# A transformer block and a mixture of experts on one core: h and u moved by 64 bytes in SBUF

## The diff under test

The two spacers shrink by 16 floats a partition, 64 bytes. In the MLP b2, xhat, hT, the second buffer of h's parts, u, u's parts and the staging tiles of the next stage's weights come 64 bytes earlier; in the experts u's parts, hT, h's parts, xhat, ys and the small tiles do. Against the weights' parts the moved parts stood at 320 modulo 512 bytes, that is 192 from the next multiple, and now stand at 256. The first buffer of h's parts in the MLP (`pair_hi`, `pair_lo`) stays.

```diff
@@ mlp0_phase
         b1, st, mv, veps, rstd = start.b1, start.st, start.mv, start.veps, start.rstd
-        m.sb("m0_apart", [P, 48])
+        m.sb("m0_apart", [P, 32])
         b2 = m.sb("m0_b2", [P, D])
@@ experts_phase
         uf = g.e_u
-        m.sb("e_apart", [P, 80])
+        m.sb("e_apart", [P, 64])
         u_hi, u_lo = (m.sb("e_u_" + n, [P, RING, GTOK], F32R) for n in ("hi", "lo"))
```

## The computation

```python
# layer 0 (8192 tokens, D = 256, MLP = 1024)
x = x + gate_msa[:, None, :] * _attention(h, padding_mask, ...)
h = _modulate(_layernorm(x), shift_mlp, scale_mlp)
h = gelu(h @ fc1_w.T + fc1_b) @ fc2_w.T + fc2_b
x = x + gate_mlp[:, None, :] * h
# layer 1: attention, then 8 experts, each takes the 1024 tokens with the highest gate
gate = softmax(tok @ Wgate.T)
vals, idx = top_k(gate.T, 8192 // 8)
g = _ln(tok[idx_flat], mlp_g, mlp_b)
y = gelu(einsum('ked,ehd->keh', g, fc1s) + b1s)
y = einsum('keh,edh->ked', y, fc2s) + b2s
tok = tok.at[idx_flat].add(y * w)
```

## The kernel as it stood

| what | us |
|---|---|
| median of three runs | 2414.26 |
| the profiled execution, its own time | 2413.18 |
| its span | 2411.4 |
| PE (TensorE matmul) busy | 2304.7 (96%) |
| PEld (weight load) busy | 2045.4 (85%) |
| DVE (VectorE) busy | 1985.5 (82%) |
| ACT (ScalarE) busy | 1472.6 (61%) |
| PE busy of 368.0 us in the MLP, 450 to 818 us | 368.00 |
| PE busy of 355.0 us in the experts, 2036 to 2391 us | 354.86 |

### Its profile

One profiled execution on the slowest core, in us unless ns is written; L12 is line 12 of the kernel. 1 busy time (PEld: TensorE's weight loads), 2 busy tenths in 40 slices (PEclk: granted clock), 3 DMA queues, 4 the chain that ended last, 5 costly groups with the idle time before them and its releaser, 6 DMA issues. The chain is left out here.

```text
span 2411.4 us, 67189 instructions
## 1 busy us (share of the span) xinstructions
PE 2304.7 (96%) x24912; PEld 2045.4 (85%) x24912; DVE 1985.5 (82%) x3836; ACT 1472.6 (61%) x2915; POOL 1035.6 (43%) x941
## 2 busy tenths in 40 slices
PE   7999999999999899999999999999999828999998
PEld 6888888799999788888888888888888717999997
DVE  7999999776676799999999999999999868666763
ACT  6999998766666455555555555555555444556553
POOL 5888888300000144444434343434343304445544
PEclk9999999999999999999999999999999956999999
DMA  4111110111010100000000000000000022344333
GB/s 147 40 43 39 44 39 27 47 34 30 24 33 24 36 15 18 13 17 13 17 13 17 13 17 13 17 13 17 14 16 17 15 62 72 86 100 89 92 58 36
DMA packets 78720, 89.21 MB, mean 37 GB/s; under 512 B 18480, under 2 KB 72496, under 8 KB 76080
## 3 DMA queue, kind: packets, MB, share of 16 engines
q1 hardware_dynamic: 66352, 71.10, 9.5%
q0 software_dynamic: 12288, 17.05, 4.3%
HBM read 62.42 MB, written 25.69 MB: 37 GB/s over the span
## 5 line engine op out<-in xcount | busy, mean ns | idle before, releaser
L1290 POOL TENSOR_TENSOR a_rq<-a_vq,minus_half 128x8 f32<-128x8 f32 x256 | 417.5, 1640 | 97.9 <-DVE a_vq L1314 97.9
L1233 ACT ACTIVATE a_sq<-a_bqk 128x512 f32<-128x512 f32 x256 | 152.8, 597 | 404.9 <-PE a_bqk L133 402.4
L1285 POOL TENSOR_TENSOR a_rstd<-a_veps,minus_half 128x1 f32<-128x1 f32 x63 | 34.7, 551 | 564.1 <-DVE a_veps L1361 564.1
L131 PE MATMUL a_bqk<-wqk_hi,a_h_lo 128*128 128x512 f32 x512 | 207.5, 405 | 3.3 <-DVE a_h_lo L1330 3.3
L133 PE MATMUL a_bqk<-wqk_hi,a_h_hi 128*128 128x512 f32 x512 | 201.1, 393 | 0.0
L132 PE MATMUL a_bqk<-wqk_lo,a_h_hi 128*128 128x512 f32 x512 | 201.0, 393 | 0.0
L1306 DVE TENSOR_TENSOR a_qk<-a_bqk,a_rq 128x512 f32<-128x512 f32 x256 | 176.1, 688 | 29.6 <-POOL a_rq L1290 29.4
L2127 DVE TENSOR_TENSOR e_u_lo<-e_u,e_u_hi 128x512 fp32r<-128x512 f32 x124 | 85.7, 691 | 112.2 <-ACT e_u_hi L2005 112.2
L1298 DVE TENSOR_REDUCE a_ss<-a_sq 128x8 f32<-128x512 f32 x256 | 173.9, 679 | 2.7 <-ACT a_sq L1233 1.0
L2000 ACT ACTIVATE e_u<-e_bu,e_b 128x512 f32<-128x512 f32 x128 | 88.1, 688 | 142.3 <-PE e_bu L133 141.1
L131 PE MATMUL a_bb<-w_parts,a_o_lo 128*128 128x256 f32 x512 | 161.3, 315 | 0.5 <-DVE a_o_lo L1404 0.5
(11 more groups left out here) (372 smaller groups left out, 8055.5 us busy)
## 6 DMA issues: line engine op xcount, KB each, us to landing
a_qk<-gates_of_rows SPq DMA_DIRECT2D x32, 256.0 KB, 4.2
tokens<-a_xs SPq DMA_DIRECT2D x64, 128.0 KB, 1.7
out<-a_xs SPq DMA_DIRECT2D x64, 128.0 KB, 1.7
e_w<-in_fc1s SPq DMA_DIRECT2D x8, 1024.0 KB, 5.2
e_w<-in_fc2s SPq DMA_DIRECT2D x8, 1024.0 KB, 4.8
a_gate<-gates_of_rows SPq DMA_DIRECT2D x122, 64.0 KB, 2.5
X<-in_x SPq DMA_DIRECT2D x56, 128.0 KB, 2.1
wst<-in_qkv_w SPq DMA_DIRECT2D x16, 128.0 KB, 2.4
```

What stands on the lines that cost most here:

```text
L131: tensor.matmul(to, w_lo, x_hi, start=start, stop=False)
L1233: nc.scalar.activation(sq[:, n * BK:(n + 1) * BK], b_qk[:, n * BK:(n + 1) * BK], ACT.Square).then_inc(s["sq"], 1)
L1290: nc.gpsimd.tensor_tensor(rq[:, 8 * n:8 * n + 8], vq[:, 8 * n:8 * n + 8], g.mhalf[:, 0:8], ALU.pow).then_inc(s["rq"], 1)
```

## Timing with the edit

The edit cost 0.69% of the run time.

| | us |
|---|---|
| kernel before, median of 4 runs (2411.61 to 2414.67) | 2413.48 |
| kernel after, median of 4 runs (2426.89 to 2432.5) | 2428.28 |
| ratio | 1.0069, 95% interval 1.0056 to 1.0082 |

A forecast was written before the change was run, and what follows sets the result against it. TensorE was taken to be busy throughout both stages at full clock, so only the matmul-to-matmul distance counted. 6144 units of 256 columns at 0 ns change each summed to 0, giving 2414 us, range 2404 to 2421.

The forecast's parts named there:

- What bounds the stages: MLP and experts: TensorE busy throughout at its full granted clock, so only the distance between matmuls can move the end.
- Places 320 and 256 cost the same where both can be read: MLP and experts at 320 against attention at 256: 115 ns per 256 columns in all, so 0 ns change.
- have no twin at 256: Down matmuls, u loaded and w2 streamed: no matmuls of their kind at 256 to read a spacing from.
- The sensitivity: Both stages, 6144 units of 256 columns: one nanosecond a unit would be 6.1 us, 0.25%.
- The way to a slower end: All 3072 down matmuls at 117 ns instead of 115 on average: about 6 us more, 2420 us; chance of slower 0.17.
- Half of the MLP's h parts stay where they are anyway: MLP: the pair buffers, half of h's parts, are not moved by the change; no size of its own.

## Review

### Why the prediction was wrong

A block here is six up matmuls (128x128 of w1 loaded, 512 columns of h streamed) and twelve down matmuls (128x128 of u loaded, 256 columns of w2 streamed); the MLP and the experts have 128 each. The weights' parts are w1 and w2.

The main cause of the 15 us: with u's and h's parts at 256 instead of 320 bytes (modulo 512) from the weights' parts, the down matmuls of both stages lose their fast spacing. Twelve of them take 1.441 us in the MLP and 1.449 us in the experts instead of 1.394 us, in 128 blocks each, which is 12 to 13 us; the up matmuls add about 4 us (1.398 and 1.383 us for six instead of 1.375). With u's parts alone moved the kernel took 2430.39 us against 2411.53 us, with h's parts alone 2420.2 us (in the MLP one of their two buffers). With everything in the MLP moved together, so that the distance stayed 320, a block of up and down matmuls kept its 2.77 us; with only the weights moved in the experts it rose to 2.83 us. The slowdown has two parts. A down matmul whose own loaded operand stands at 256 takes 120 ns instead of 118, and the spacing of 113 ns, which half of the down matmuls had before, is lost as soon as some operand around them stands at 256: in the last microseconds of the slower kernel six matmuls whose operands had stayed at 320 took 118 ns each, 113 ns in the faster one.

**What bounds the stages: right.** The prediction said that TensorE is busy all through both stages at its full clock, and that only the distance from matmul to matmul can move the end. All that was added is in those stages, with the same instructions and no new waits, and all but about 0.4 us of it (an estimate, from 0.8 us more at a clock of 0.50 at the start of the experts) at the full clock.

**"Places 320 and 256 cost the same where both can be read": this step failed.** It compared attention, whose loaded h stands at 256 from its streamed weights, with up matmuls at 320, and found 230 ns for 512 columns in both. That reading was true, but of a form with one load to 512 streamed columns. At 256 that form costs little by itself: in the kernel with h's parts alone moved, six up matmuls took 1.384 and 1.385 us instead of 1.375 and 1.374. The down matmuls have one load to 256 columns, and there the change moved the spacing of the fast half from 113 to 120 ns, and that of the other half from 118 to 119. And a 256 next door is not free: behind the moved h the down matmuls, at 320, lost their fast half. The prediction said that the down matmuls "have no twin at 256", and then gave them a change of 0 ns in its sum all the same.

**The sensitivity: right, and it was the warning.** One nanosecond on each of the 6144 units of 256 columns was put at 6.1 us. The measured change is 17 us over those units, 2.8 ns each.

**The way to a slower end: the right effect, mis-sized.** It let all down matmuls run at the 117 ns that the first half of a block showed, 6 us more and 2420 us. With h's parts alone moved this is what the experts did: both halves at 118 ns, and the kernel at 2420.2 us. With u's parts moved as well the matmuls went to 120 ns, beyond both spacings that the prediction had read, the first half too (0.714 to 0.722 and 0.729 us for six), and the up matmuls behind them rose. 3072 down matmuls at about 4 ns more are 12 to 13 us, where 2 ns had been assumed. The low chance given to it followed from the failed step.

**"Half of the MLP's h parts stay where they are anyway": of no help.** In the kernel after, the up matmuls on the buffer that had not moved rose more (1.375 to 1.406 us for six) than those on the buffer that had (to 1.390 us). Their spacing depends on the matmuls ahead of and behind them, so an operand that stays put is not untouched.

The page "TensorE: Matmul & The Clock Gate" of the Trainium skill, section "Step-by-step: what each phase is for", says of the engine's two SBUF read ports: "Loading the next tile's weights doesn't steal SBUF read bandwidth from the running matmul." By that rule the distance between the two operands should not matter, and the time would have been the 2414 us that was predicted. The runs differ: with ScalarE and VectorE idle, the last down matmuls took 113 ns each with the loaded operand at 320 from the streamed one and 120 ns at 256. The measurement decides; that it is the load which disturbs the stream is the likely reading and not shown, and what the two would share stays open.

### What to carry to other kernels

Where TensorE runs without gaps and every matmul brings its own weight load, the relative place of the loaded and the streamed operand in SBUF is a setting worth some tenths of a per cent: 64 bytes moved this kernel by 0.7%. Look at the spacing of starts, position by position in the repeating block, not at durations or a stage's average; a block whose halves have different spacings (118 and 113 ns a matmul here) has something to lose. One badly placed operand can take the fast spacing from well placed neighbours, so all operands of a stage have to be placed together: moving u's parts alone or h's alone cost 18.9 and 8.7 us, both together 15. And take a twin as evidence only if it has the same number of streamed columns to a load: the matmuls of 512 columns showed almost nothing of what those of 256 columns did.

### What the runs showed of the hardware

- The spacing of float32r matmuls with 128x128 loaded and 256 columns streamed was 113 ns (last half of a block) where all operands stood at a distance of 320 modulo 512 bytes, and 120 ns at 0, 256 and 384, at a granted clock of 1.00. Where matmuls at 256 and at 320 took turns, those at 256 took 120 ns and those at 320 took 118. The weight load's median duration on record in the down matmuls rose with it, from 188 to 192 ns.
- It is the distance and not the address: moving both operands by 64 bytes left a block at 2.77 us.
- A spacing is carried over to matmuls whose operands did not move. With only h's parts at 256, the down matmuls behind them, at 320, took 1.426 instead of 1.394 us for twelve in the experts; with only u's parts at 256, the up matmuls, at 320, took 1.403 instead of 1.374 us for six. The effects of two moved operands did not add up (ratios 1.0079 and 1.0039 alone, 1.0069 together).
- Not tried: distances other than these four, whether 192, the mirror of 320, is as good, and matmuls without a load each, which would show whether the load is what disturbs the stream.
